# A two-layer graph network on 8 cores: own order per engine, 18 tiles with U stationary, row 0 read ahead of x

## What was changed

The common list of steps and the load planner go; each engine, and the queue of loads, gets a written order of its own. `ones r c` takes tile (r, c) into the sum of row r on PE (7 tiles, 1 before), `psum` on POOL (12 tiles, 0 before), `sum` on DVE (17). `colT r c` (18 tiles) replaces `col`: U's high and low fp32r parts (UH) are stationary, the tile's high and low parts move, and the result is gathered transposed in `accT`; ACT makes the high parts (`hi`), POOL the low ones (`lo`), and DVE the d0 column of the product (`s`: 4 scalar_tensor_tensor of 128x512 a tile), which PE turns at the end (`sfold`, 5 rows). Row 0 is read ahead of x. 12 slots replace 17. The bias of U is added by DVE straight out of PSUM; the chain from row sum to d0 runs on DVE and POOL from PSUM; scaling U moves from ACT to DVE; d0 of the layer's rows is applied after the projection. "own" is as before.

```diff
-SLOTS = 10
-MORE_SLOTS = 7
+SLOTS = 12
-HI_RING = 8
+HI_RING = 4
-END_ORDER = (3, 0, 4, 1, 5, 2, 6, 7)
+END_ORDER = (2, 5, 4, 6, 3, 1, 7, 0)
+PE_ORDER = """
+ones 0 4, ones 0 5, turn 0, ones 0 7, hidden 0, turn 1, deg 0, turn 2, ones 1 2, ones 1 3, hidden 1, row 1 0
+turn 3, ones 1 5, hidden 2, hidden 3, turn 4, colT 0 0, hidden 4, row 2 0, turn 5, deg 1, hidden 5, turn 6
+col 1 1, hidden 6, col 0 1, turn 7, row 2 1, hidden 7, deg 2, row 3 0, row 3 1, col 2 2, row 3 2, ones 3 7
+colT 0 2, deg 3, col 1 2, row 4 0, row 4 1, colT 3 3, row 4 2, colT 0 3, row 4 3, row 5 0, colT 1 3, deg 4
...
+row 7 1, col 4 5, row 7 2, col 6 6, row 7 3, row 7 4, colT 0 6, row 7 5, colT 1 6, row 7 6, colT 2 6, deg 7
+colT 3 6, sfold 0, sfold 1, colT 4 6, sfold 2, col 5 6, sfold 3, sfold 4, late 2, late 5, turn0 2, late 4
...
+turn0 1, own 5, late 7, proj 1, turn0 7, late 0, proj 7, own 4, turn0 0, own 6, proj 0, own 3, own 1, own 7
+own 0
+"""
+POOL_ORDER = """
+psum 0 0, psum 0 1, psum 0 3, norm 0, psum 0 6, norm 1, norm 2, psum 1 1, norm 3, pow0 0, pow1 0, norm 4
+loop 0, ul 0, lo 0 0 0, psum 1 4, lo 0 0 1, norm 5, psum 1 7, norm 6, norm 7, psum 2 3, pow0 1, pow1 1
...
+LOAD_ORDER = """
+t 0 0 0, t 0 1 1, t 0 2 2, t 0 3 3, t 0 4 4, t 0 5 5, x 0, weights, x 1, t 0 6 6, x 2, t 0 7 7, x 3, t 1 1 5
...
+                if kind == "psum":
+                        then(nc.gpsimd.tensor_tensor(pool_rsum, pool_rsum, tile[:, 0:2], ALU.add))
+                        last = nc.gpsimd.tensor_tensor(pool_rsum, pool_rsum, tile[:, 2:4], ALU.add)
...
+                if kind == "lo":
+                    nc.gpsimd.tensor_tensor(low_half, tile, hi[:, high_of(r, c, half)[0]].bitcast(F32), ALU.subtract
...
+                if kind == "colT":
+                        for j in range(2):
+                            b = 2 * half + j
+                            nc.tensor.matmul(ps[:, bank, :], Uparts[:, 0, b], high[:, j], start=b == 0, stop=False)
+                            nc.tensor.matmul(ps[:, bank, :], Uparts[:, 1, b], high[:, j], start=False, stop=False)
+                            last = nc.tensor.matmul(ps[:, bank, :], Uparts[:, 0, b], low_half[:, j], start=False,
+                                                    stop=b == QB - 1)
```

More of the change, by code:

```diff
@@ L25 @@
 ACT = mybir.ActivationFunctionType
+AXIS = mybir.AxisListType
 CORES = 8
@@ L53 @@
+BANK_T = 6
+PROJ_BANKS = (7, 3)
 RESULT_BANKS = (4, 5, 2, 6)
[L54 to L91, removed]
[7 rows of a table removed]
[L99 to L102, removed]
@@ L105, in tiles_of @@
[L105 to L162, removed]
@@ new lines @@
+PE_ORDER = """
[3 more added lines that the diff above has]
+colT 0 2, deg 3, col 1 2, row 4 0, row 4 1, colT 3 3, row 4 2, colT 0 3, row 4 3, row 5 0, colT 1 3, deg 4
+colT 2 3, row 5 1, col 4 4, row 5 2, col 0 4, row 5 3, row 5 4, colT 1 4, deg 5, colT 2 4, row 6 0, colT 3 4
@@ new lines @@
+row 6 1, col 5 5, row 6 2, row 6 3, colT 0 5, row 6 4, colT 1 5, row 6 5, row 7 0, colT 2 5, deg 6, colT 3 5
+row 7 1, col 4 5, row 7 2, col 6 6, row 7 3, row 7 4, colT 0 6, row 7 5, colT 1 6, row 7 6, colT 2 6, deg 7
+colT 3 6, sfold 0, sfold 1, colT 4 6, sfold 2, col 5 6, sfold 3, sfold 4, late 2, late 5, turn0 2, late 4
+proj 2, turn0 5, late 6, proj 5, turn0 4, late 3, proj 4, turn0 6, late 1, turn0 3, proj 6, own 2, proj 3
+turn0 1, own 5, late 7, proj 1, turn0 7, late 0, proj 7, own 4, turn0 0, own 6, proj 0, own 3, own 1, own 7
@@ L165, in build_program, with steps_of @@
+xa 6, xa 3, xa 1, xa 7, xa 0
+"""
+UNITS = ("ones", "row", "col", "colT", "late", "own")
+def steps_of(text):
+    return [tuple(int(w) if w.isdigit() else w for w in step.split()) for step in text.replace("\n", ",").split(",")
+            if step.strip()]
 def build_program():
-    nc = bass.Bass("TRN2", target_bir_lowering=False)
+    nc = bass.Bass("TRN2", target_bir_lowering=False, dynamic_dma_scratch_size=1024)
     adj = nc.dram_tensor("adj", [GROUPS, GROUPS, P, QB, GN], F32, kind="ExternalInput").ap()
@@ L175, in build_program @@
     out = nc.dram_tensor("out", [QB, P, DF], F32, kind="ExternalOutput").ap()
[L177 to L184, removed]
@@ L185, in build_program, with count @@
-    add_of = {step: e for e, step in enumerate(adds)}
-    last_add = {(step[2] if step[0] == "col" else step[1]): e for e, step in enumerate(adds)}
+    pe_steps, dve_steps = steps_of(PE_ORDER), steps_of(DVE_ORDER)
+    act_steps, pool_steps = steps_of(ACT_ORDER), steps_of(POOL_ORDER)
+    loads = steps_of(LOAD_ORDER)
+    def count(steps, *kinds):
+        return {step: i + 1 for i, step in enumerate(step for step in steps if step[0] in kinds)}
+    nth = {}
+    for steps, together in ((pe_steps, [("own",)]), (dve_steps, [("stats", "stats2"), ("lov", "olov"), ("add",)]),
+                            (act_steps, [("hi", "ohi")]), (pool_steps, [("norm", "norm2"), ("lo", "olo")])):
+        grouped = [kind for kinds in together for kind in kinds]
+        for kinds in together + [(kind,) for kind in {step[0] for step in steps} if kind not in grouped]:
+            nth.update(count(steps, *kinds))
@@ new lines, in build_program @@
+    unit_of = {step: 2 * i for i, step in enumerate(step for step in pe_steps if step[0] in UNITS)}
+    units = 2 * len(unit_of)
+    turned_cols = [step[1:] for step in pe_steps if step[0] == "colT"]
+    turned_rows = sorted({r for r, _ in turned_cols})
+    turned_groups = sorted({c for _, c in turned_cols})
+    plain_adds = [step for step in dve_steps if step[0] == "add" and step[1:] not in turned_cols]
+    turned_adds = [step for step in dve_steps if step[0] == "add" and step[1:] in turned_cols]
@@ L188, in build_program @@
+    sums_of = [[step for step in dve_steps if step[0] == "sum" and step[1] == r] for r in range(GROUPS)]
+    pool_sums_of = [[step for step in pool_steps if step[0] == "psum" and step[1] == r] for r in range(GROUPS)]
     opens_row = {}
-    for step in steps:
-        if step[0] in ("row", "ones"):
+    for step in pe_steps:
+        if step[0] in ("ones", "row"):
             opens_row.setdefault(step[1], step)
+    stays, loaded, fill = {}, [0] * SLOTS, {}
+    for n, load in enumerate(loads):
+        if load[0] == "t":
+            _, r, c, k = load
+            loaded[k] += 1
+            stays.setdefault((r, c), []).append((k, loaded[k]))
+            fill[k, loaded[k]] = (r, c, len(stays[r, c]) == 1)
@@ new lines, in first_stay, with last_stay, readers @@
+    def first_stay(r, c):
+        return stays[r, c][0]
+    def last_stay(r, c):
+        return stays[r, c][-1]
+    def readers(r, c, first):
+        only = len(stays[r, c]) == 1
+        early = [step for step in (("ones", r, c), ("row", r, c), ("sum", r, c), ("psum", r, c)) if step in nth]
+        late = [step for step in (("col", r, c), ("colT", r, c)) if step in nth]
+        late += [("late", r)] if c == OWN else []
+        late += [("own", c)] if r == OWN else []
+        return (early if first else []) + (late if only or not first else [])
@@ new lines, in build_program @@
+        own_ok = sem("own_ok")
+        stats_ok = sem("stats_ok")
+        ubias_ok = sem("ubias_ok")
+        sum_ok = sem("sum_ok")
+        fold_ok = sem("fold_ok")
+        degA_ok = sem("degA_ok")
+        d0_ok = sem("d0_ok")
+        d1_ok = sem("d1_ok")
+        U_ok = sem("U_ok")
+        s_ok = sem("s_ok")
+        lov_ok = sem("lov_ok")
+        add_ok = sem("add_ok")
+        accT_add = sem("accT_add")
+        sred_ok = sem("sred_ok")
+        late_read = sem("late_read")
+        aggT_ok = sem("aggT_ok")
@@ L299, in load_x_again, with hidden_at, hidden_before @@
-        def load_x_again(queue, i):
-            queue.dma_start(xs[:, i % X_RING], x[END_ORDER[i]]).then_inc(x_again[i % X_RING], 16)
+            return tiles[:, SLOTS - X_SLOTS + g // 2, half:half + 2].rearrange("p c (b f) -> p (c b) f", f=DF)
+        def hidden_at(g):
+            if g in SIDE_BANKS:
+                return 4, xs[:, 0].rearrange("p (h b) f -> p h (b f)", h=2)
+            return 6, turned
+        def hidden_before(g):
+            same = [q for q in range(g) if (q in SIDE_BANKS) == (g in SIDE_BANKS)]
+            return same[-1] if same else None
@@ new lines, in build_program, with half_tile, wait_loaded, wait_low @@
+        pool_rsum = xs[:, 1].rearrange("p (h b) f -> p h (b f)", h=2)
+        bias2 = rsum.rearrange("p h (b f) -> p (h b) f", f=DF)
+        row_psum = [ps[:, bank:bank + 2, 0:2 * UW].rearrange("p k (b n) -> p k b n", b=2) for bank in (0, 2)]
+        def half_tile(k, half):
+            at = slice(2 * half, 2 * half + 2)
+            return tiles[:, k, at], low[:, k, at]
+        def wait_loaded(engine, stay):
+            engine.wait_ge(slot_in[stay[0]], 16 * stay[1])
+        def wait_low(engine, *part):
+            kind = "o" if len(part) == 2 else ""
+            if (kind + "lov",) + part in nth:
+                engine.wait_ge(lov_ok, nth[(kind + "lov",) + part])
+            else:
```

(208 more changed lines are left out.)

563 lines of the change are left out of this document (316 added, 247 removed), and 7 rows, old and new, of the table at.

## The computation

```python
h = relu(layernorm(x))
h = (h @ W1.T + b1) @ W2.T + b2                       # 256 -> 128 -> 256
A = adj + eye; d0 = rowsum(A) ** -0.5
x = x + (d0[:, None] * A * d0[None, :]) @ h           # layer 0
h = relu(layernorm(x))
d1 = rowsum(adj) ** -0.5                              # 0 where the sum is 0
x = x + relu(((d1[:, None] * adj * d1[None, :]) @ h) @ W + b)   # layer 1
```

## The kernel as it stood

| what | before |
|---|---|
| time (median of 3) | 414.5 us |
| profiled execution, span of its slowest core (5) | 413.4 us |
| spans of the 8 cores | 405.6 to 413.4 us |
| PE busy | 354.9 us (86%) |
| DVE, POOL, ACT busy | 179.1, 126.7, 100.9 us |
| PE busy in 20 to 60 us, granted clock | 18.1 of 40 us, 0.63 |
| PE busy in 60 to 100 us, granted clock | 32.7 of 40 us, 0.81 |
| PE busy in 140 to 180 us, granted clock | 38.0 of 40 us, 0.96 |
| PE busy in 220 to 300 us, granted clock | 80.0 of 80 us, 1.00 |
| DMA in 20 to 60 us | 343 GB/s, share 1.01 |
| DMA read in all | 92.08 MB |

### Its profile

The page is one execution under the profiler, slowest core; times in us unless marked ns, Lnnn a source line. Parts: engine busy times, 40 slices in busy tenths (PEclk is TensorE's granted clock), DMA queues, the critical chain, the costliest instruction groups (busy, mean ns, idle before and its releaser), DMA issues.

```text
span 413.4 us, 7195 instructions; the slowest of 8 cores (405.6 to 413.4 us)
## 1 busy us (share of the span) xinstructions
PE 354.9 (86%) x2640; PEld 339.1 (82%) x2640; DVE 179.1 (43%) x323; ACT 100.9 (24%) x194; POOL 126.7 (31%) x162
## 2 busy tenths in 40 slices
PE   0564538949899899979999999999999999999975
PEld 0454537949799899979999999999998999888854
DVE  1468745936823614430404130021237645666523
ACT  0433214213420010010010001003325466465310
POOL 2033571472251320030022003004341766155430
PEclk9986558878789989999999999999999999999989
DMA  6999999996949999997978990033969673100001
GB/s 131 345 338 338 346 346 321 305 334 232 312 135 304 323 327 287 337 328 282 308 265 286 278 319 34 2 122 142 312 226 314 212 274 134 36 19 0 2 0 51
DMA packets 15154, 93.06 MB, mean 225 GB/s; under 512 B 1680, under 2 KB 2832, under 8 KB 5008
## 3 DMA queue, kind: packets, MB, share of 16 engines
q1 hardware_dynamic: 14400, 89.99, 65.6%
q10 hardware_dynamic: 720, 2.62, 2.2%
HBM read 92.08 MB, written 0.52 MB: 224 GB/s over the span
## 4 chain that ended last, share of the span: by engine, by line
PE 66%; DMA 12%; DVE 6%; POOL 5%; issue 4%; ACT 3%; SPq 2%; DVEq 0%; POOLq 0%; ACTq 0%
PE ps L621 50%; DMA tiles<-adj 9%; DMA more_tiles<-adj 3%; PE ps L693 3%; PE ps L709 3%; PE ps L710 3%; PE ps L711 3%; ACT hY L522 2%; DVE rsum L466 2%; DVE stats L419 1%; PE ps L641 1%; POOL power L392 1%; SPq L314 1%; POOL ln_scale L358 1%; PE ps L661 1%
## 5 line engine op out<-in xcount | busy, mean ns | idle before, releaser
L621 PE MATMUL ps<-U,tiles 128*128 128x129 f32 (+1 forms) x1376 | 168.0, 284 | 7.9 <-ACT U L564 5.2
L621 PEld LDWEIGHTS ps<-U,tiles 128*128 128x128 f32 x1376 | 165.1, 200 | 9.0 <-issue 8.8
L436 DVE TENSOR_TENSOR acc<-acc,ps 128x258 f32<-128x258 f32 x60 | 25.2, 423 | 141.1 <-PE ps L621 138.6
L621 PE MATMUL ps<-U,more_tiles 128*128 128x130 f32 (+1 forms) x672 | 79.1, 278 | 2.9 <-DMA more_tiles<-adj 2.8
L621 PEld LDWEIGHTS ps<-U,more_tiles 128*128 128x128 f32 x672 | 77.8, 194 | 3.1 <-issue 2.9
L389 POOL TENSOR_SCALAR degree<-acc 128x4 f32<-128x4 f32 x8 | 3.5, 431 | 132.3 <-ACT acc L569 132.2
L608 PE MATMUL ps<-ident,hY 128*128 128x128 f32 x64 | 11.9, 349 | 30.3 <-ACT hY L522 16.4
L369 POOL TENSOR_TENSOR low<-tiles,hi 128x1024 fp32r<-128x1024 f32 x16 | 37.7, 2377 | 0.1
L569 ACT ACTIVATE acc<-ps 128x520 f32<-128x520 f32 x8 | 4.8, 599 | 133.7 <-PE ps L661 133.7
L608 PEld LDWEIGHTS ps<-ident,hY 128*128 128x128 f32 x64 | 9.9, 182 | 31.1 <-issue 31.1
L709 PE MATMUL ps<-hi,Yparts 128*128 128x512 f32 x64 | 26.6, 416 | 2.4 <-DVE Yparts L503 2.4
(11 more groups left out here) (56 smaller groups left out, 336.2 us busy)
## 6 DMA issues: line engine op xcount, KB each, us to landing
tiles<-adj SPq DMA_DIRECT2D x55, 1024.0 KB, 7.5
more_tiles<-adj SPq DMA_DIRECT2D x24, 1024.0 KB, 9.4
more_tiles<-x SPq DMA_DIRECT2D x8, 512.0 KB, 16.9
xs<-x ACTq DMA_DIRECT2D x5, 512.0 KB, 4.5
xs<-x SPq DMA_DIRECT2D x3, 512.0 KB, 10.4
out<-hY SPq DMA_DIRECT2D x4, 128.0 KB, 1.7
Wl1s<-Wl SPq DMA_DIRECT2D x1, 256.0 KB, 7.4
W1s<-W1t SPq DMA_DIRECT2D x1, 128.0 KB, 4.2
```

The lines of the kernel that those rows point to most:

```text
L436: nc.vector.tensor_tensor(acc[:, at, 0:COL_ONE], acc[:, at, 0:COL_ONE], ps[:, 4 + half, 0:2 * UW].rearrange("p (b n) -> p b n", b=2)[:, :, ...
L621: last = nc.tensor.matmul(ps[:, bank, b * UW + cols.start:b * UW + cols.stop], tile[:, j, at:at + P], operand(j), start=opens and b == 0 a ...
```

## Timing with the edit

New time over old: 1.0496, so slower.

The changed kernel takes 434.5 us (median of 4 runs, 433.87 to 435.4) where the one before takes 414.5: ratio 1.0496, 95% interval 1.0474 to 1.0518. It is 20 us slower. In the profiled execution the eight cores span 422.2 to 432.3 us.

A forecast was written before the change was run, and what follows sets the result against it. The prediction took TensorE to bound the kernel from about 100 us: fourth row sum near 118 us plus 253 us of TensorE work gives 371, plus perhaps 15 us of stalls and clock, near 386 us; range 371 to 404.

The forecast's parts named there:

- TensorE bounds the kernel from about 100 us on.: Whole kernel: TensorE starves before about 100 us, then is busy for nearly all of every stretch at clock 0.91 to 1.00.
- A colT saves about 0.9 us over a float32 unit, 10 us net.: Saturated stage: colT about 2.7 us against 3.58; 18 tiles save 15 to 16 us, about 5 us given back.
- The first U near 43 us, the second near 68, the fourth row sum near 118.: Start: at 343 GB/s row 0 is in by about 31 us, row 3 by 113; U comes 15 to 20 us earlier.
- Ones tiles cost nothing where TensorE idles.: Early rows: six of the ones tiles, about 3.5 us each, are extra TensorE work but lie where it idles.
- 253 us left after the fourth row sum, and some 15 us of stalls and clock.: From near 118 us: TensorE's remaining units and tail take 253 us; stalls and a clock under full cost perhaps 15 more.
- The way to the other side: GpSimd's order holds up row sums in the early rows, about 420 us.: Early rows: psums and norms on GpSimd delay row sums and slots, losing the head start; about 420 us; slower given 0.07.

## Review

### Why the prediction was wrong

It forecast 386 us, 371 to 404, and faster at 0.90; measured are 434.5 us against 414.5 before. The main cause is the column of d0 that the turned tiles (colT: U stationary, the tile moving) do not give by the product: 72 operations of 128x512 on VectorE (67 scalar_tensor_tensor, 5 tensor_scalar; called sacc here), placed ahead of GpSimd's low parts of the same tiles. With them left out, and with them their five turns on TensorE (about 5 us there), the kernel took 401.8 us, 32.7 us less than the changed kernel and 13 us faster than before.

Of the 46 us between the forecast and the profiled span of 432.3 us, 15 were there at the fourth row sum and 31 came after it.

- *TensorE bounds the kernel from about 100 us on.* True of the kernel before, carried over unchecked. **This is the step that failed.** In the changed kernel TensorE has to wait for VectorE, and for GpSimd behind it: from 140 to 300 us TensorE was busy for 140.2 us (155.2 before) and VectorE for 117.3 (38.8 before). From 284 to 314 us VectorE was busy for 28.4 of 30 us, while TensorE waited 7.3 us for an addition that stands behind sacc. The sum counted only TensorE's units after the fourth row sum, and gave VectorE's new work no term. It could have been had from the diff, which gives four operations of 512 columns for each of 18 tiles, on top of 179 us of busy time, and lets each low part wait for them. (Five of the 72 are not scalar_tensor_tensor, as the text on the change has it, but the shorter tensor_scalar.)
- *A colT saves about 0.9 us over a float32 unit, 10 us net.* The pace was right: 0.23 us from matmul to matmul. Without the d0 column the turned scheme is worth more than forecast: 401.8 us against 423.8 with all 18 as plain float32 columns, 22 us. Some of that may be the plain columns' waits for PSUM (14.8 us in that run), so the size stays open. With the d0 column the scheme is a loss of 10.8 us (434.5 against 423.8).
- *The first U near 43 us, the second near 68, the fourth row sum near 118.* The sum let the transfers start at 0 and run at 343 GB/s; they started at about 2 us and brought 278 GB/s over the first 38.4 us, and the last tile of row 0 landed at 38.4 us, not 31. VectorE had its part of the row sum folded by 41.4 us. TensorE took the last tile into that sum itself (6.8 us from start to start; it belongs to the sum and could not be passed by), and then came, in its fixed order, the hidden product (3.6 us) and a turn (1.7 us), until 50.5 us, at a granted clock of 0.50, the lower of its two levels (1.2 GHz). The first U product started at 61.3 us, where it had started at 60.6 before. The fourth row sum came at 133.4 us: 5.6 us ahead of before, not 20.
- *Ones tiles cost nothing where TensorE idles.* Held for the end, as a net result: with plain columns, six of seven moved to VectorE took 26 us of TensorE's busy time away and left the end where it was (422.6 and 423.8 us). It did not hold for the first row sum, which came at 44.0 us in place of 50.1 once TensorE had no tile of that row but one.
- *253 us left after the fourth row sum, and some 15 us of stalls and clock.* 299 us were: 36 us without a matmul (before, from its fourth row sum: 13 us) and 263 us busy. The 15 us for stalls were about the size of what the kernel before had shown, and it had no such chain. The 263 us were run at a mean granted clock of 0.95, against 0.98 before.
- *The way to the other side: GpSimd's order holds up row sums in the early rows, about 420 us.* The side was right, the way was not. Moving its 12 row sums to VectorE made the kernel slower, 440.1 us, and the early row sums came no sooner. What GpSimd does hurt by is how it meets VectorE: with the low parts of colT moved onto VectorE the kernel gained 10.2 us (424.4 us), and a sacc operation then took 0.85 us in the mean and not 1.35. A low part is also shorter there (1.22 us in the median, 2.73 on GpSimd), so not all of the gain need be the clash.

The serial order of sacc and low part is not the cause by itself. With sacc working on a constant and nothing waiting for it, the time was 436.0 us: the operations were then 1.52 us long in the mean, and additions and row sums behind them came late instead. How the 32.7 us split between VectorE's plain work (67 x 0.75 + 5 x 0.48 = 53 us) and the lengthening (the other 42 of 94.7 us) was not isolated. With the whole turned scheme taken out (all 18 tiles as plain columns) the kernel took 423.8 us and was still 8 to 9 us behind the one before, by the rest of the rebuild; whether these come from 12 slots (89 tile loads in place of 79, 102.6 MB read in place of 92.1), from the orders, or from that run's own waits for PSUM stays open. The kernel without the d0 column came close to what the loads allow (DMA share 1.00 from 140 to 300 us), so its 401.8 us may hide some of what the turned products save.

### What to carry to other kernels

When work is taken from the bounding engine, write a budget for every engine that receives the side work, stage by stage, and look at what stands behind it in that engine's order. A product that loses a column by being turned has to get it from somewhere; here that column cost 33 us, and without it the turned products were 22 us better than plain ones. Price VectorE and GpSimd together when both read SBUF with two operands, not each by its own durations. And an early wait saved counts only if the engine that must use it has nothing queued ahead.

### What the runs showed of the hardware

A scalar_tensor_tensor of VectorE with two operands in SBUF went from 0.75 to 2.6 us while GpSimd ran tensor_tensor subtractions of 2.35 us: one for one, as if each took the place for a whole instruction. Row sums went from 1.23 us alone to 3.2 us beside GpSimd, and GpSimd's two subtractions beside them took 6.51 us in place of 4.7. An addition with one operand in PSUM was not lengthened: all 13 of them took 0.67 to 0.69 us, also the one at 298.73 us, which GpSimd's subtraction of 298.96 us ran beside. The Trainium skill, page "SBUF — State Buffer", section "Who interferes with whom", says that a VectorE instruction with two SBUF inputs contends with a GpSimd instruction that reads SBUF. The Trainium skill, same page, section "Summary: rules for kernel authors", says that the second of the two to issue "fully blocks" until the first finishes. This case's trace agrees with both: 0.75 us alone, 2.6 beside a 2.35 us subtraction. The view of the additions out of PSUM, and DVE's timeline beside POOL's, 149 to 158 us:

```profile
L594 DVE TENSOR_TENSOR accT<-accT,ps x13: 674/681/690, 134.4 to 318.6; 128x512 f32<-128x512 f32 x13
```

```profile
149.87 1.22 DVE L529 TENSOR_TENSOR rsum<-rsum,tiles 128x1024 f32<-128x1024 f32 x1
151.19 3.18 DVE L530 TENSOR_TENSOR rsum<-rsum,tiles 128x1024 f32<-128x1024 f32 x1
154.48 3.21 DVE L529 TENSOR_TENSOR rsum<-rsum,tiles 128x1024 f32<-128x1024 f32 x1
157.79 1.23 DVE L530 TENSOR_TENSOR rsum<-rsum,tiles 128x1024 f32<-128x1024 f32 x1
```

```profile
150.09 6.51 POOL L462 TENSOR_TENSOR low<-tiles,hi 128x1024 fp32r<-128x1024 f32 x2 [2.75 <-DVE sacc L578]
```

A stall of TensorE costs more than its idle time. After the 7.3 us wait, the first matmuls start 0.43 us apart, not 0.23, as at 1.2 GHz instead of 2.4, for some 2.7 us (six matmuls, about 1.3 us more than at 0.23); the granted clock of the stretch from 306 to 340 us was 0.85:

```profile
313.96 0.76 PE L876 MATMUL ps<-hi,UH 128*128 128x512 f32 x1 [7.30 <-DVE accT L594]
314.52 0.63 PE L877 MATMUL ps<-hi,UH 128*128 128x512 f32 x1
314.95 0.63 PE L878 MATMUL ps<-low,UH 128*128 128x512 f32 x1
...
317.25 0.39 PE L878 MATMUL ps<-low,UH 128*128 128x512 f32 x1
317.48 0.40 PE L876 MATMUL ps<-hi,UH 128*128 128x512 f32 x1
```

A ones tile moves 2 columns and a U tile 130, and they take nearly the same: 3.49 us (65.73 to 69.22 us on PE's timeline, granted clock 1.00) against 3.58. The weight loads beside them (PEld) were busy as long as the matmuls, 32.1 of 32.2 us for the ones tiles and 171.7 of 173.5 us for the U tiles, which fits the loads of the 128x128 float32 blocks setting the pace; no run tests it.

```profile
65.73 3.63 PE L787 MATMUL ps<-pick_one,tiles 128*128 128x2 f32 x32
69.22 2.03 PE L832 MATMUL ps<-W1s,turned 128*128 128x128 f32 x16
```
